# Two transformer layers with routed experts: VectorE's steps of the second layer are put at other tiles, and the one-hots become a step of their own

**Trace summary.** How to read it: one execution, slowest core, us unless ns; L and a number is a source line. 1 busy time by engine, 2 the same in 40 slices (tenths; PEclk the granted TensorE clock), 3 DMA queues, 4 the chain that set the end, 5 groups by cost and what they waited for, 6 DMA issues and landing times. The chain is left out here.

```text
span 1317.2 us, 19863 instructions
## 1 busy us (share of the span) xinstructions
PE 1210.1 (92%) x6662; PEld 618.6 (47%) x6662; DVE 844.1 (64%) x1944; ACT 881.5 (67%) x1570; POOL 275.7 (21%) x210
## 2 busy tenths in 40 slices
PE   4699999899999998999999999999785999999996
PEld 2233333233333332343434343434233899999995
DVE  5256577376564778888878788888773544444442
ACT  1488778678777666676766666766562567777775
POOL 3113222213211010121222222222121122221211
PEclk8799999899999999999999999999897999999998
DMA  5264242241344031214131313121749122112110
GB/s 167 71 163 106 92 147 87 86 145 61 116 144 144 17 112 51 87 42 109 40 113 50 113 49 113 50 88 59 230 147 277 40 72 57 57 50 61 53 50 5
DMA packets 102235, 122.54 MB, mean 93 GB/s; under 512 B 8882, under 2 KB 87986, under 8 KB 102131
## 3 DMA queue, kind: packets, MB, share of 16 engines
q1 hardware_dynamic: 79302, 89.12, 21.8%
q10 hardware_dynamic: 18400, 19.27, 4.9%
q0 software_dynamic: 4432, 12.87, 3.3%
HBM read 46.89 MB, written 24.27 MB: 54 GB/s over the span
## 5 line engine op out<-in xcount | busy, mean ns | idle before, releaser
L740 ACT ACTIVATE w_space<-bank 128x512 f32<-128x512 f32 x1024 | 552.1, 601 | 245.1 <-PE bank L510 232.3
L943 DVE TENSOR_REDUCE negm<-bank 128x1 f32<-128x512 f32 x512 | 329.4, 681 | 85.7 <-PE bank L545 85.1
L510 PE MATMUL bank<-w_space 96*128 96x512 bf16 (+1 forms) x1024 | 325.6, 383 | 38.0 <-DMA w_space<-work_space 14.2
L530 PE MATMUL bank<-w_space 128*32 128x512 f32 x2048 | 275.1, 609 | 3.1 <-DVE w_space L1099 3.1
L545 PE MATMUL bank<-w_space 96*128 96x512 bf16 x512 | 197.6, 386 | 12.9 <-DVE negm L943 11.1
L510 PEld LDWEIGHTS bank<-w_space 96*128 96x128 bf16 (+1 forms) x1024 | 91.5, 99 | 236.1 <-ACT w_space L740 139.6
L695 PE MATMUL bank<-w_space,work_space 128*128 x624 | 141.0, 379 | 0.0
L545 PEld LDWEIGHTS bank<-w_space 96*128 96x128 bf16 x512 | 49.6, 97 | 190.0 <-DVE negm L943 137.0
L576 PE MATMUL bank<-work_space,wqkv_sb 128*128 128x512 f32 x256 | 124.7, 612 | 7.3 <-DMA wqkv_sb<-in_w_qkv_dram 6.2
L1388 POOL TENSOR_TENSOR work_space<-w_space,work_space 128x1024 bf16<-128x1024 f32 x32 | 69.0, 2156 | 270.7 <-ACT work_space L783 161.8
L695 PEld LDWEIGHTS bank<-w_space,work_space 128*128 128x128 f32 x624 | 115.6, 190 | 14.1
(11 more groups left out here) (155 smaller groups left out, 1282.7 us busy)
## 6 DMA issues: line engine op xcount, KB each, us to landing
w_space<-work_space SPq DMA_DIRECT2D x372, 128.0 KB
w_space<-in_w_dram SPq DMA_DIRECT2D x14, 1024.0 KB, 15.1
work_space<-rows_dram SPq DMA_DIRECT2D x39, 256.5 KB, 2.6
work_space<-in_x_t_dram ACTq DMA_DIRECT2D x8, 512.0 KB, 3.6
work_space<-in_x_dram ACTq DMA_DIRECT2D x8, 512.0 KB, 4.6
x_dram<-xo SPq DMA_DIRECT2D x16, 256.0 KB, 4.6
h_dram<-row_sb SPq DMA_DIRECT2D x16, 256.0 KB, 3.9
work_space<-h_dram ACTq DMA_DIRECT2D x8, 512.0 KB, 3.9
```

The lines of the kernel that those rows point to most:

```text
L510: nc.tensor.matmul(bank[:, :], k_stack[0:rows, b % 2, HEADS_AT_ONCE * g + j, kt * P:(kt + 1) * P], q_stack[0:rows, b % 2, HEADS_AT_ONCE * ...
L530: last = nc.tensor.matmul(pv_bank[VW * j:VW * (j + 1), :], v_aug[:, 1 - b % 2, at:at + VW], probs[:, q % PROBS, j, :], start=(kt == 0), st ...
L740: nc.scalar.activation(probs[:, q % PROBS, j, :], st_bank(b, c)[0][:, :], ACT.Exp, scale=SCALE).then_inc(exps, 1)
L943: ve.tensor_reduce(negm[:, c // TT, c % TT:c % TT + 1], mx_ring.bank(b, (g, c))[:, :], axis=AX.X, op=ALU.max, negate=True).then_inc(mx_rin ...
```

**Timings so far.**

| what | value |
|---|---|
| median of three runs | 1321.78 us |
| profiled execution | 1318.96 us |
| its span | 1317.2 us |
| mean granted TensorE clock | 0.978 of full speed |
| TensorE (PE) busy | 1210.1 us, 92% of the span |
| VectorE (DVE) busy | 844.1 us, 64% |
| ScalarE (ACT) busy | 881.5 us, 67% |
| GpSimd (POOL) busy | 275.7 us, 21% |

**Computes.**

```python
x = _layernorm(x + attn1(x))                       # layer 1, 16 heads of 16
n = _layernorm(x, ln1_w, ln1_b)                    # layer 2
q, k, v = split(n @ w_qkv)
a = softmax(q @ k.T / sqrt(DK))                    # its rows' maxima are large: they are subtracted
x1 = x + (a @ v) @ w_proj
xf = _layernorm(x1, ln2_w, ln2_b)
logits = xf @ gate_w + gate_b
one_hot = jax.nn.one_hot(jnp.argmax(logits, axis=-1), E)
y = sum_e one_hot[e] * (gelu(xf @ w1[e]) @ w2[e])
out = _layernorm(x + x1 + y)
```

**Patch.** Only the second layer's tables are changed, and one step is split. `BT0`, `BT2`, `DV2`, `BT3` and `DV3` (VectorE's transposes and divisions behind the attention) get other tiles, `M0` (moments of the first half) comes four tiles earlier, `GT0`, `HT1` and `GT1` come two tiles earlier on TensorE, and VectorE reads the logits three (`GT0`) and two (`GT1`) tiles earlier; the routing sums `RT` come two tiles later for TensorE and four for VectorE, and GpSimd's dispatch of the rows six tiles later. The one-hots, which came right behind the reading of `GT1`, are a step `OH`, at the tile at which the logits of `GT1` are read and right behind it in the order. After the stages the last batch calls `OH` right behind `GT1`, in the place that it had.

```diff
@@ -65,14 +65,14 @@
          mk=(7, 0), V0=(8, 3), V1=(10, 3), NG0=(14, 1)))
 ATTENDED = (
     dict(BT0=(5, 2), DV0=(5, 3), BT1=(9, 2), DV1=(9, 3), PT0=(11, 2), BT2=(13, 2), DV2=(13, 3)),
-    dict(NG1=(2, 2), OC0=(5, 2), NG2=(6, 0), BT0=(6, 1), DV0=(9, 1), OC1=(9, 2), NG3=(10, 1),
-         BT1=(11, 0), DV1=(11, 3), PT0=(12, 3), OC2=(13, 2), BT2=(13, 3), DV2=(15, 3)))
+    dict(NG1=(2, 2), OC0=(5, 2), NG2=(6, 0), BT0=(6, 3), DV0=(9, 1), OC1=(9, 2), NG3=(10, 1),
+         BT1=(11, 0), DV1=(11, 3), PT0=(12, 3), OC2=(13, 2), BT2=(14, 3), DV2=(17, 0)))
 FINISHED = (
     dict(BT3=(1, 2), DV3=(1, 3), PT1=(2, 1), RB=(2, 3), WO0=(7, 0), WO1=(10, 0), R1=(10, 3),
          N10=(11, 1), N11=(12, 1), R2=(13, 1), N20=(14, 0), N21=(14, 2)),
-    dict(OC3=(1, 2), BT3=(1, 3), DV3=(2, 1), PT1=(2, 3), WO0=(4, 3), M0=(5, 2), WO1=(7, 0), R2=(7, 1),
-         N20=(8, 0), M1=(8, 0), HT0=(9, 3), N21=(10, 0), GT0=(11, 3), HT1=(13, 0), GT1=(13, 3),
-         RT=(15, 0)))
+    dict(OC3=(1, 2), BT3=(1, 3), DV3=(1, 3), PT1=(2, 3), WO0=(4, 3), M0=(5, 2), WO1=(7, 0), R2=(7, 1),
+         N20=(8, 0), M1=(8, 0), HT0=(9, 3), N21=(10, 0), GT0=(11, 1), HT1=(12, 2), GT1=(13, 1),
+         OH=(13, 3), RT=(15, 2)))
 
 MIXED = (
     dict(BT3=(1, 2), DV3=(1, 3), PT1=(2, 1), RB=(2, 2), WO0=(4, 3), WO1=(5, 2), R1=(6, 1),
@@ -90,10 +90,10 @@
             HT1=0, other=1),
            dict(T1=0, qA=2, qB=2, mq=2, kA=2, kB=2, mk=3, V0=5, V1=6, other=1))
 DVE_LAG = (dict(other=0),
-           dict(qA=3, qB=6, kA=6, kB=6, BT0=1, DV0=1, BT1=1, DV1=1, BT2=1, DV2=1, BT3=1, DV3=1,
-            PT0=1, PT1=1, N20=2, N21=3, GT0=3, GT1=2, RT=1, M0=5, M1=1, other=0),
+           dict(qA=3, qB=6, kA=6, kB=6, BT0=1, DV0=1, BT1=1, DV1=1, BT2=1, DV2=1, BT3=0, DV3=0,
+            PT0=1, PT1=1, N20=2, N21=3, GT0=2, GT1=2, RT=3, M0=1, M1=1, other=0),
            dict(qA=2, qB=2, kA=2, kB=2, other=0))
-POOL_LAG = (dict(other=0), dict(mq=1, other=0),
+POOL_LAG = (dict(other=0), dict(mq=1, RT=4, other=0),
            dict(mq=1, other=0))
 SP_LAG = (dict(other=0), dict(mk=3, other=0),
            dict(mk=3, other=0))
@@ -1158,10 +1158,11 @@
                                      o.bank(b, name)[:, 0:2 * E].rearrange("p (t e) -> p t e", t=2),
                                      gate_b_sb[:, :].unsqueeze(1).to_broadcast([P, 2, E]), ALU.add
                                      ).then_inc(o.drain_sem(b, name), 1)
-                    if u:
-                        dve.wait_ge(*o.empty(b, "GT0"))
-                        dve.wait_ge(*o.empty(b, "GT1"))
-                        one_hots(b - BATCH)
+                elif name == "OH":
+
+                    dve.wait_ge(*o.empty(b, "GT0"))
+                    dve.wait_ge(*o.empty(b, "GT1"))
+                    one_hots(b - BATCH)
                 elif name == "RT":
                     rows_of_tokens(b, b - BATCH)
 
@@ -1337,6 +1338,7 @@
             tile_in(2)
             task("GT0", LAST)
             task("GT1", LAST)
+            task("OH", LAST)
             weights_of(3)
             task("RT", LAST)
             tile_in(3)
```

**Effect.** The edit cost 1.3% of the run time.

The changed kernel takes 1340.15 us (median of four runs, 1335.19 to 1341.76) against 1322.12 us before (four runs): the ratio is 1.0129, with an interval of 1.0091 to 1.0167. It is about 18 us slower. The profiled executions differ by 1339.51 - 1318.96 = 20.6 us.

A forecast was written before the change was run, and what follows sets the result against it. TensorE was taken to set the second layer's pace, so only its waits for VectorE could be returned: 5.9 + 3 - 1.5 (cost of moved bursts) = 7.4 us, giving 1314 us, range 1303 to 1323 us.

The forecast's parts named there:

- The frame: Second layer: TensorE sets the pace, work and instructions stay the same, only TensorE's standing still for VectorE can be returned.
- The removed stop: L599's wait for VectorE to read the logits, 4.1 us in five stops, would go: 6 x 0.98 = 5.9 us.
- The spread stops of the maxima matmuls: TensorE's waits for VectorE to empty one of two banks, 7.2 us with the hidden part; about half, 3 us, removed.
- The stops for ScalarE: TensorE's waits for ScalarE in the second layer, 7.0 us, would stay because ScalarE's places are not changed.
- The way to be slower: BT3 and DV3 back to back, lagged routing on next projections: two 0.5 us stops per batch, 7 us, 1329 us; slower 0.10.

The follow-up runs named there:

- the start of a stage put back: The changed kernel with only the routing sums RT (all three engines), DV2, BT3 and DV3 put back to their old places: 1337.79 us, ratio 1.0137.

**Why the prediction was wrong.**

The forecast was 1314 us, faster by 8 us; the kernel takes 1340.15 us, slower by 18 us. In what follows a quad is four of the 64 score tiles of a stage, and the split is the four short steps by which VectorE turns a group's row maxima into `neg_parts`, the operand of TensorE's transpose of the maxima (L599).

- **The frame held.** TensorE sets the pace in the second layer, the work is the same (19863 instructions, VectorE 844.1 us busy before and 845.2 after), and what could change was when TensorE stops.
- **The removed stop was counted as a gain of 5.9 us; it was only exchanged.** This is the step that failed. The transpose of the maxima (L599) did wait 4.1 us, in five stops of quad 14, for VectorE to read the logits, and this wait is gone. Before, its operand was ready 1.9 us ahead of it. The change put the one-hots, some 1.1 us of VectorE, directly ahead of the split that makes this operand, so that L599 now stops about 0.70 us for it in the same five places, and the maxima matmul behind it 0.30 us. Quad 14 went from 5.15 to 5.47 us. The prediction asked when the bank would be free and not what the moved burst would now stand ahead of. With the one-hots put behind the split instead, both stops were gone and quad 14 took 4.44 us: even then 0.71 us a stage, not the 0.98 us that were counted, and a later maxima matmul stopped 0.58 us for the one-hots.
- **The spread stops of the maxima matmuls were to halve, 3 us; they doubled.** Before, they were twelve stops of 5.3 us in all, after 27 of 11.1 us. The regular ones before (0.36 us in quad 8 of every stage, 0.33 us in quad 10 of most) are still there after (0.37 and 0.33 us), and new ones came in the quads 1, 2 and 14. Not read from the trace was where the split stands: at the head of the quads 2, 6, 10 and 14, outside the tables. The division of the fourth group (DV3), the moments of the first half (M0) and the one-hots were each moved right ahead of one of these.
- **The stops for ScalarE were to stay, "for its places are not changed".** One is changed: ScalarE has a part of HT1, the transposes ahead of the second gate product, and HT1 comes two tiles earlier. The stops went from six of 7.0 us to eleven of 9.4 us. With ScalarE's part of HT1 one tile later, the two quads concerned were 0.59 us shorter.
- **The way to be slower was right in kind and near in size, but it was only a part.** It had BT3 and DV3 back to back and the routing at the next batch's projections, two stops of 0.5 us in each of seven stages, 7 us. Both stops are there (about 0.45 us in quad 2 and, in most stages, 0.29 to 0.54 us in quad 1), and the quads 0 to 2 of the seven stages are 5.8 us longer. It had neither the split nor ScalarE, where most of the rest of the loss came up.

The main cause, outright: the moved steps make TensorE stop at new places in every stage of the second layer from its second batch on, 2.67 us in a stage of 68.43 us. Seven stages hold 21.5 us, 4.5 of them from two drops of TensorE's clock and 17.0 us from the stops. It does so because VectorE now has other work directly ahead of what TensorE needs next (the split and the maxima) and ScalarE has HT1 ahead of an exponential. The largest part is the gate products with HT1 and the one-hots: this group alone, on the kernel before, made the stage 1.30 us longer and took 1332.06 us against 1318.47 us, a ratio of 1.0102 (1.0050 to 1.0154) where the whole change has 1.0129; with this group alone put back, the changed kernel took 1331.83 us and the stage was 1.72 us shorter. The parts do not add up exactly: with the gate group back quad 14 took 4.55 us where it took 5.15 us before, as the second transpose of the attention (BT2) no longer stands ahead of the logits, and with the start of a stage put back quad 0 became 0.54 us longer by a new stop.

The drops of the clock add 4.5 us in the profiled execution of the change. They came in a quad 3 of the middle stages in all five traces that have the new stop in quad 2, and in none of the three that lack it (the kernel before, the gate group alone, the start put back). They are not the main cause: in executions with the same mean granted clock, 0.974, the kernel before took 1322.21 us, the change 1339.51 us and the gate group alone 1331.37 to 1334.47 us. What they cost by themselves was not tried. The five traces have one to three such drops each, eight in thirty stages with the same stops, and other places have drops too: the gate group alone has two in the second layer, near 498 and 938 us, that the trace before lacks. What decides whether the clock falls stays open.

**What to carry to other kernels.**

When a wait has two conditions, work out both as they will be after the change before the first is paid for: an earlier bank is worth nothing if the operand is made by the same engine behind the step that was moved. Before a burst is moved on an engine that runs its steps in a fixed order, list all that runs there at that tile, also what the tables don't name, and the other engines on which the same step has a part. A move that frees one place takes its time at another: 1.1 us of one-hots put behind the split took one stop away and made another of 0.58 us.

**What was not expected of the hardware.**

TensorE's clock fell behind short stops: after a stop of 0.44 us and, 3 us later, one of 1.40 us the granted clock was half (the score matmul at 0.61 us, not 0.38), though TensorE was busy for 12.67 of the 14.80 us ahead of it. The stop of 1.40 us is in the trace before too, at the same place and with no drop; the one ahead of it is new. The pair is not enough by itself: it stands in six stages of each of five traces, once as 0.44 and 1.40 us and else as 0.45 and 1.1 us, and eight of these thirty stages have a drop.

The Trainium skill, "TensorE: Matmul & The Clock Gate", section "A second HAM failure mode: psum-queue depth-cycling", tells of a kernel in which frequent small idle times between groups of matmuls make the clock swing between its two levels. The trace after agrees in part: half the clock came behind stops under 1.5 us in two stages, with 4.5 us lost, but such stops passed without a drop in the other four.
